# Part of each layer norm moved in front of the barrier between stages

### What is the reference?

```python
def _layernorm(x, axis=-1, eps=1e-05):
    m = jnp.mean(x, axis=axis, keepdims=True)
    v = jnp.var(x, axis=axis, keepdims=True)
    return (x - m) / jnp.sqrt(v + eps)
...
    x = x + jnp.tanh(g_xattn[0]) * _L0_xattn_ref(_layernorm(x, axis=-1), ctx_4096, ...)
    x = x + jnp.tanh(g_ffn[0]) * _L0_ffn_ref(_layernorm(x, axis=-1), ...)
...
    x = x + jnp.tanh(g_xattn[3]) * _L3_xattn_ref(_layernorm(x, axis=-1), ctx_4096, ...)
    x = x + jnp.tanh(g_ffn[3]) * _L3_ffn_ref(_layernorm(x, axis=-1), ...)
```

### Which lines change?

The eight `LayerNorm` objects are now made in `build`, and each stage gets its own (`ln`) and the next one's (`following`). At the end of a stage VectorE makes the statistics of tiles 0 to 2 between and behind the adds, with the aggregations of tiles 0 and 1, and GpSimd the inverse deviations of tiles 0 and 1. Behind the barrier VectorE makes the statistics of tile 3 and the aggregations of tiles 2 and 3 (`vector_rest`), GpSimd the other two inverse deviations. Feed-forward stages and the first one count their adds with a new semaphore `added`. In the second attention stage TensorE transposes ahead of piece 6 instead of piece 8. The two buffers of output weights of an attention stage swap roles by round (`self.G - 1 - r`), so that the last round doesn't lie in the buffer shared with the normed tiles.

```diff
@@ class LayerNorm
+    def vector_stats(self, dve, t):
         c = self.c
-        for t in range(NT + 1):
-            if t < NT:
-                dve.bn_stats(c.stats[:, t, :], c.x[:, t, :]).then_inc(self.stats_done, 1)
-            if t:
-                self.wait_stats(dve, self.STATS[t - 1])
-                dve.bn_aggr(c.meanvar[:, t - 1, :], c.stats[:, t - 1, :]).then_inc(self.stats_done, 1)
+        if t < NT:
+            dve.bn_stats(c.stats[:, t, :], c.x[:, t, :]).then_inc(self.stats_done, 1)
+        if t:
+            self.wait_stats(dve, self.STATS[t - 1])
+            dve.bn_aggr(c.meanvar[:, t - 1, :], c.stats[:, t - 1, :]).then_inc(self.stats_done, 1)
...
+    def vector_added(self, dve, t):
+        if t:
+            dve.wait_ge(self.added, self.added_before + t)
+            self.vector_stats(dve, t - 1)
+
+    def vector_rest(self, dve):
+        self.vector_stats(dve, NT - 1)
+        self.vector_stats(dve, NT)
+        self.vector_scale(dve)
+
+    def gpsimd(self, pool, tiles=range(NT)):
...
@@ gated_lora (the other feed-forward stages and the first stage in the same way)
             def _(pool):
-                ln.gpsimd(pool)
+                ln.gpsimd(pool, range(2, NT))
                 for i in (0, 2):
                     w.low(pool, i)
                 after.first_lo(pool)
+                following.gpsimd(pool, range(2))
...
-                ln.vector_norm(dve)
+                ln.vector_rest(dve)
...
                     dve.scalar_tensor_tensor(c.x[:, t, :], tmp[:, t, :], c.gates[:, 5:6], c.x[:, t, :],
-                                             ALU.mult, ALU.add)
+                                             ALU.mult, ALU.add).then_inc(following.added, 1)
+                    following.vector_added(dve, t)
...
@@ Attention
     def pe_next_piece(self, pe, p, ln):
 
+        if p == self.ln_piece:
+            ln.tensor_turn(pe)
         if p == 4 * 2:
-            ln.tensor_turn(pe)
             ln.wait_parts(pe)
         self.pe_piece(pe, p)
...
+        if self.Q - NT <= q < self.Q - 1 and h == GROUP - 1:
+            self.wait(dve, self.x_done, self.adds(q, h))
+            following.vector_stats(dve, t)
...
+        self.ln_piece = 6 if self.rope else 8
...
-                    self.gpsimd(pool, ln)
+                    ln.gpsimd(pool, range(2, NT))
+                    self.gpsimd(pool)
+                    following.gpsimd(pool, range(2))
```

More of the change, by code:

```diff
@@ L53, in __init__ @@
         self.norms = self.turns = self.chained = 0
+        self.streamed = 0
         self.chain_done = self.sem("chain_done")
@@ L84, with __init__ @@
 class LayerNorm:
-    def __init__(self, core, turn=True):
+    def __init__(self, core, turn=True, streamed=False):
         self.c, self.n, self.turns = core, core.norms, core.turns
@@ L96, in __init__ @@
             core.ln_sems = [core.sem(f"ln_{s}") for s in (
-                "stats_done", "rstd_done", "normed", "turned", "hi_done", "lo_done")]
-        self.stats_done, self.rstd_done, self.normed, self.turned, self.hi_done, self.lo_done = core.ln_sems
+                "stats_done", "rstd_done", "normed", "turned", "hi_done", "lo_done", "added")]
+        self.stats_done, self.rstd_done, self.normed, self.turned, self.hi_done, self.lo_done, self.added = \
+            core.ln_sems
+        self.added_before = NT * core.streamed
+        core.streamed += streamed
     def wait_stats(self, eng, k):
@@ L120, with vector_scale @@
     AGGR = [2 * t + 3 for t in range(NT - 1)] + [2 * NT]
-    def vector_norm(self, dve):
+    def vector_stats(self, dve, t):
         c = self.c
-        for t in range(NT + 1):
-            if t < NT:
-                dve.bn_stats(c.stats[:, t, :], c.x[:, t, :]).then_inc(self.stats_done, 1)
-            if t:
-                self.wait_stats(dve, self.STATS[t - 1])
-                dve.bn_aggr(c.meanvar[:, t - 1, :], c.stats[:, t - 1, :]).then_inc(self.stats_done, 1)
+        if t < NT:
[3 more added lines that the diff above has]
+            dve.bn_aggr(c.meanvar[:, t - 1, :], c.stats[:, t - 1, :]).then_inc(self.stats_done, 1)
+    def vector_scale(self, dve):
+        c = self.c
         self.wait_stats(dve, 2 * NT)
@@ L134, in vector_norm @@
                               ALU.subtract, ALU.mult).then_inc(self.normed, 1)
-    def gpsimd(self, pool):
+    def vector_norm(self, dve):
+        for t in range(NT + 1):
+            self.vector_stats(dve, t)
+        self.vector_scale(dve)
[6 more added lines that the diff above has]
+        self.vector_stats(dve, NT)
+        self.vector_scale(dve)
+    def gpsimd(self, pool, tiles=range(NT)):
         c = self.c
-        for t in range(NT):
+        for t in tiles:
             self.wait_stats(pool, self.AGGR[t])
@@ L170, in wait_parts, with setup_and_quant_product @@
         self.wait_lo(eng, DC)
-def setup_and_quant_product(nc, core, a, ctxT_raw):
+def setup_and_quant_product(nc, core, a, ctxT_raw, ln, following):
     c = core
     KT = SC // P
-    ln = LayerNorm(c, turn=False)
     loaded_x, loaded_small, loaded_ctxT = (c.sem(n) for n in ("loaded_x", "loaded_small", "loaded_ctxT"))
@@ L595, in pe_output @@
         three(pe, c.bank(self.wo_bank(q, h)), [o[0:HD, h * P:(h + 1) * P] for o in self.oT[q % 2]],
-              [w[0:HD, h, :] for w in self.wos[q // 4 % 2]], h == 0 or q < self.SCALED,
+              [w[0:HD, h, :] for w in self.wos[(self.G - 1 - q // 4) % 2]], h == 0 or q < self.SCALED,
               h == GROUP - 1 or q < self.SCALED)\
@@ L769, in act_split_wo @@
         heads = slice(2 * part, 2 * part + 2)
-        act.activation(self.wos[r % 2][0][0:self.HD, heads, :], self.wo_raw[0:self.HD, heads, :], ACT.Copy)\
+        act.activation(self.wos[(self.G - 1 - r) % 2][0][0:self.HD, heads, :], self.wo_raw[0:self.HD, heads, :], ACT.Copy)\
            .then_inc(self.wo_hi, 1)
@@ L949, in dve_output_low, with dve_add @@
         dve.tensor_tensor(low, made, high, ALU.subtract).then_inc(self.o_lo, 1)
-    def dve_add(self, dve, q, h):
+    def dve_add(self, dve, q, h, following):
         c, t = self.c, q % 4
@@ L962, in dve_add, with vector @@
                                  ALU.mult, ALU.add).then_inc(self.x_done, 1)
+        if self.Q - NT <= q < self.Q - 1 and h == GROUP - 1:
+            self.wait(dve, self.x_done, self.adds(q, h))
+            following.vector_stats(dve, t)
     def adds_at(self, s):
         return [(q, h) for q, h in self.heads_at(s) if h == GROUP - 1 or q < self.SCALED]
-    def vector(self, dve, ln):
-        ln.vector_norm(dve)
+    def vector(self, dve, ln, following):
+        ln.vector_rest(dve)
         if self.norm:
@@ L980, in vector @@
             for q, h in late[1:] if s % 4 == 0 and not self.rope else late:
-                self.dve_add(dve, q, h)
+                self.dve_add(dve, q, h, following)
             if 0 <= s < self.U:
@@ L1026, in pool_split_wo @@
         self.wait(pool, self.wo_hi, 2 * r + part + 1)
-        high, low = (w[0:self.HD, heads, :] for w in self.wos[r % 2])
+        high, low = (w[0:self.HD, heads, :] for w in self.wos[(self.G - 1 - r) % 2])
         pool.tensor_tensor(low, self.wo_raw[0:self.HD, heads, :], high, ALU.subtract).then_inc(self.wo_lo, 1)
@@ L1064, in pool_query_turn, with gpsimd @@
         pool.tensor_tensor(rows[:], rows[:], self.q_turn[t][:], ALU.add).then_inc(self.q_rows, 1)
-    def gpsimd(self, pool, ln):
-        ln.gpsimd(pool)
+    def gpsimd(self, pool):
         for s in range(-self.LEAD, self.END):
@@ L1144, in first_lo, with run @@
             self.pool_split_qkv(pool, 0, part)
-    def run(self, w_o, extra):
-        c, HD, KB, ln = self.c, self.HD, self.KB, LayerNorm(self.c)
+    def run(self, w_o, extra, ln, following):
+        c, HD, KB = self.c, self.HD, self.KB
         self.w_o = w_o
+        self.ln_piece = 6 if self.rope else 8
         self.ln_slot = 4 - self.LEAD
@@ L1203, in _ @@
                 def _(dve):
-                    self.vector(dve, ln)
+                    self.vector(dve, ln, following)
                 @block.tensor
@@ L1240, in wait, with lora_experts @@
         pe.wait_ge(self.lo_done, i + 1)
-def lora_experts(nc, core, a, after, ctxT_raw):
+def lora_experts(nc, core, a, after, ctxT_raw, ln, following):
     c, E, R, K = core, 8, 64, 128
     ctxT_hi, ctxT_lo = c.sem("ctxT_hi_done"), c.sem("ctxT_lo_done")
-    ln = LayerNorm(c)
     S = lambda n: c.sem(f"l0f_{n}")
@@ L1374, in _, with sparse_rows @@
                     last.then_inc(out_done, 1)
-def sparse_rows(nc, core, a, after):
+def sparse_rows(nc, core, a, after, ln, following):
     c, F, SP_, RANK = core, 1792, 32, 16
     BL, M = F // SP_, F // P
-    ln = LayerNorm(c)
     S = lambda n: c.sem(f"l1f_{n}")
@@ L1544, in _, with gated_lora @@
                         last.then_inc(out_used, 1)
-def gated_lora(nc, core, a, after):
+def gated_lora(nc, core, a, after, ln, following):
     c, E, R = core, 4, 8
     G = E * R + E
-    ln = LayerNorm(c)
     S = lambda n: c.sem(f"l2f_{n}")
```

(20 more changed lines are left out.)

### What did one profiled run look like?

The page is one execution under the profiler, slowest core; times in us unless marked ns, Lnnn a source line. Parts: engine busy times, 40 slices in busy tenths (PEclk is TensorE's granted clock), DMA queues, the critical chain, the costliest instruction groups (busy, mean ns, idle before and its releaser), DMA issues. The chain is left out here.

```text
span 1712.3 us, 27568 instructions
## 1 busy us (share of the span) xinstructions
PE 1551.4 (91%) x9560; PEld 929.5 (54%) x9560; DVE 1192.2 (70%) x2211; ACT 1085.3 (63%) x1934; POOL 999.1 (58%) x693
## 2 busy tenths in 40 slices
PE   3998999999999997888989999999976899999778
PEld 1475666666666643344545555555423777675333
DVE  7447778778787787764567776777744577779763
ACT  3368877778778773432487778777852476667261
POOL 2647867758677573443476667666542275656161
PEclk8999999999999999899999999999998999999888
DMA  5115646456464455502145454544441176565520
GB/s 212 37 53 127 157 84 158 109 128 152 89 158 104 98 126 108 199 0 91 47 112 140 116 134 104 136 115 99 103 97 62 47 155 132 109 123 119 148 86 25
DMA packets 245754, 188.30 MB, mean 110 GB/s; under 512 B 23744, under 2 KB 237120, under 8 KB 238320
## 3 DMA queue, kind: packets, MB, share of 16 engines
q1 hardware_dynamic: 236768, 146.17, 36.9%
q10 hardware_dynamic: 8848, 40.37, 7.4%
HBM read 76.35 MB, written 1.05 MB: 45 GB/s over the span
## 5 line engine op out<-in xcount | busy, mean ns | idle before, releaser
L1017 POOL TENSOR_TENSOR l1x_probs<-l1x_exp,l1x_probs 128x768 bf16<-128x768 f32 x128 | 233.3, 1826 | 97.4 <-ACT l1x_probs L726 97.3
L1017 POOL TENSOR_TENSOR l2x_probs<-l2x_exp,l2x_probs 128x512 bf16<-128x512 f32 x128 | 164.0, 1282 | 81.0 <-ACT l2x_probs L726 80.6
L718 ACT ACTIVATE l1x_exp<-psum,l1x_exp_bias,l1x_q_scale 128x768 f32<-128x768 f32 x128 | 126.5, 988 | 114.6 <-DVE l1x_exp_bias L908 113.4
L31 PE MATMUL psum<-round_weights_hi,context_T_hi 128*128 128x256 bf16 (+1 forms) x640 | 172.8, 270 | 11.7 <-PEq L1570 6.1
L1022 POOL TENSOR_TENSOR round_weights_lo<-round_weights,round_weights_hi 128x1024 bf16<-128x1024 f32 (+1 forms) x60 | 124.2, 2074 | 92.6 <-ACT round_weights_hi L759 92.6
L32 PE MATMUL psum<-round_weights_lo,context_T_hi 128*128 128x256 bf16 (+1 forms) x640 | 172.7, 270 | 0.0
L33 PE MATMUL psum<-round_weights_hi,context_T_lo 128*128 128x256 bf16 (+1 forms) x640 | 172.6, 270 | 0.0
L1017 POOL TENSOR_TENSOR l3x_probs<-l3x_exp,l3x_probs 128x768 bf16<-128x768 f32 x64 | 116.2, 1823 | 61.5 <-ACT l3x_probs L726 61.4
L718 ACT ACTIVATE l2x_exp<-l2x_exp,l2x_exp_bias 128x512 f32<-128x512 f32 x128 | 92.0, 719 | 89.2 <-DVE l2x_exp_bias L900 88.4
L726 ACT ACTIVATE l1x_probs<-l1x_exp 128x768 bf16<-128x768 f32 x128 | 136.7, 1068 | 1.0
L906 DVE TENSOR_REDUCE l1x_score_max<-psum 128x1 f32<-128x768 f32 x128 | 121.8, 952 | 11.8 <-PE psum L33 11.8
(11 more groups left out here) (387 smaller groups left out, 4763.7 us busy)
## 6 DMA issues: line engine op xcount, KB each, us to landing
l1x_pT<-l1x_prob_blocks SPq DMA_DIRECT2D x504, 96.0 KB, 2.3
l2x_pT<-l2x_prob_blocks SPq DMA_DIRECT2D x504, 64.0 KB, 2.0
l3x_pT<-l3x_prob_blocks SPq DMA_DIRECT2D x248, 96.0 KB, 2.3
round_weights<-l_qkv_dram ACTq DMA_DIRECT2D x12, 1536.0 KB, 6.8
l1x_wo_raw<-l_wo_dram ACTq DMA_DIRECT2D x7, 1024.0 KB, 4.8
l2x_wo_raw<-l_wo_dram ACTq DMA_DIRECT2D x7, 1024.0 KB, 5.6
round_weights<-l_qkv_dram SPq DMA_DIRECT2D x4, 1536.0 KB, 9.9
l3f_w_raw<-l_w_dram SPq DMA_DIRECT2D x6, 1024.0 KB, 12.4
```

The lines of the kernel that those rows point to most:

```text
L31: pe.matmul(out, lh, rh, start=first, stop=False)
L718: act.activation(E[:], E[:] if self.rope else c.ps[:, lo:hi], ACT.Exp, bias=self.bias[:, i:i + 1], scale=scale, accum_out=self.sums[:, i:i ...
L1017: pool.tensor_tensor(low, self.E[u % 3][:], high, ALU.subtract).then_inc(self.p_lo, 1)
```

### How fast was the old version?

| | us |
|---|---|
| median of 3 runs | 1715.87 |
| profiled execution | 1714.09 |
| its span | 1712.3 |
| TensorE matmul busy | 1551.4 (91%) |
| VectorE busy | 1192.2 (70%) |
| ScalarE busy | 1085.3 (63%) |
| GpSimd busy | 999.1 (58%) |
| 32 x `bn_stats` (L126), median of one | 0.668 |
| 32 x `bn_aggr` (L129), median of one | 0.166 |
| 32 x power (L143), median of one | 0.724 |

### What was predicted before the run?

Moved norm work removes nothing and pays only where engines in front had room and the norm behind was waited for. Costs and gains at seven barriers summed to +6.4 us, forecasting 1722 us, range 1715 to 1728.

### Faster or slower?

Run time stayed within half a per cent, up by 0.39%.

The changed kernel took 1720.95 us (median of 20 runs, 1717.27 to 1726.0) and the kernel before, run beside it, 1714.13 us (20 runs, 1711.49 to 1720.99). The ratio is 1.0039, with a 95% interval of 1.003 to 1.0049: 6.7 us slower by the ratio, 6.8 by the medians. The profiled execution took 1721.99 us, with a span of 1720.2 us.

A forecast was written before the change was run, and what follows sets the result against it.

The forecast's parts named there:

- a sum of gains and costs at the seven barriers: All seven barriers, in order: +2.75, +1.4, -0.5, +3.1, -2.2, +3.0, -1.2, or +6.4 us.
- one term of 2.1 us: Start of the last feed-forward stage: a gain of 2.1 us from its norm being ready sooner.
- another was too small: Start of the gated stage: a gain of 2.2 us, as its last normed tile waited for GpSimd.
- the tails of the product of layer 0, the sparse rows and the gated stage: Ends of these stages, adds back to back: moved passes, aggregations and second inverse deviation cost +3.1 us each.
- the first feed-forward stage, whose adds stand apart: End of the first feed-forward stage: its adds are spaced, so the moved work costs only +1.8 us.
- 0.35 us were to be won: Start of the first feed-forward stage: it waits for weights loaded behind the barrier, so only -0.35 us.
- the attention stages gain nothing at their start: Starts of attention stages: context products or the mask hold them, so 0 at second and third, about -0.4 us at first.
- the sparse rows gain 1.4 us at their start: Barrier from the first attention stage into the sparse rows: an earlier norm gains 1.4 us.
- the tails of the first and third attention stages lose 0.9 each: Ends of the first and third attention stages: the moved work costs +0.9 us each.
- The strongest way to be faster: Attention starts: VectorE, freed 2.2 us earlier, also sets their start, repaying most of three +3.1: about 1710 us.

### Why was the prediction right, and where its terms were off?

The forecast was 1722 us, by a sum of gains and costs at the seven barriers that came to 6.4 us on top of 1715.87. The kernel took 1720.95 us, 6.8 us more than the 1714.13 of the kernel before (ratio 1.0039, interval 1.003 to 1.0049). The direction rests on the mechanism that was forecast. That the sums agree within half a microsecond is in part luck: one term of 2.1 us didn't come as forecast, another was too small, and the clock of TensorE had no term.

The main cause: at four of the seven barriers (behind the product of layer 0, the first feed-forward stage, the sparse rows and the gated stage) the tail in front has no room behind the last add for the moved work, and what follows doesn't wait for the norm. With the move made at these four alone the kernel was 8.9 us slower than before (1.0052, interval 1.0035 to 1.0069). With it made at the other three alone it was 2.4 us faster (0.9986, interval 0.9972 to 0.9999). The two add up to 6.5 us, about the whole change. The powers on GpSimd are about 4.1 us of it: with only these put back behind the four barriers, the ratio fell from 1.0039 (1.003 to 1.0049) to 1.0015 (1.0004 to 1.0025). The rest is put down to the statistics passes: with the powers behind, the four tails were still 6.2 us longer than before, against 10.2 with the whole change. Two things aren't parted from this. TensorE's clock fell at the start of two attention stages with the powers in front, and stayed up with them behind. And the earlier place of the transposes in the second attention stage was never measured alone. The swapped output-weight buffers alone left the time as it was (1.0008, interval 0.9995 to 1.0022).

The steps, one by one:

- Forecast: the tails of the product of layer 0, the sparse rows and the gated stage grow by 3.1 us each. Near, a little less. In the gated stage the way from the first add to the last grew from 6.15 to 7.41 us and the way from the last add to the first statistics behind the barrier from 1.06 to 2.75, together 2.95 us; for the sparse rows it was 2.96 and for the first stage 2.6. The first stage as a whole took 34.1 to 34.2 us with the work in its tail and 31.0 to 32.0 without.
- Forecast: the first feed-forward stage, whose adds stand apart, grows by 1.8 us. Right: +1.70 (1.05 us from the last add to the statistics before, 2.75 after), since only what comes behind the last add counts. At this stage's own start 0.35 us were to be won, as its weights are loaded behind the barrier. Right: ScalarE's first weight conversion came 4.93 us behind the load's issue, against 5.30.
- Forecast: the attention stages gain nothing at their start, the first of them 0.4 us. Right for the second and third, wrong for the first. With the last normed tile 2.14 us sooner the transposes of the third attention stage started 6.22 us behind the barrier's first statistics, against 6.28: TensorE was in its context products. In the second, VectorE's wait for the mask grew from 2.10 to 5.24 us. In the first the transposes didn't come sooner but 1.67 us later (6.91 us behind the first statistics, against 5.24): TensorE had been idle for 2.79 us instead of 1.09, and its granted clock was 0.68 over the first 5.3 us instead of 1.00. The second attention stage began in the same way, after 4.07 us instead of 1.13. The forecast had put no term on the clock.
- Forecast: the gated stage gains 2.2 us at its start. The mechanism was right, the size too small. With the move at the three paying barriers alone it took 34.81 us where it was 37.64, 2.8 us less. The last normed tile was 2.14 us sooner, and TensorE's granted clock was 0.62 over the first 18 us of that stage, where it had been 0.53. In the traces of all seven kernels it was 0.53 or 0.54 with the norm as before and 0.62 to 0.72 with the early norm. That the clock gave the missing half microsecond is argued from this, not isolated.
- Forecast: the last feed-forward stage gains 2.1 us at its start. This step missed: it took the norm alone for what was waited for, but the load of the first expert's weights, issued behind the barrier and behind other loads, arrived at nearly the same time. That load had landed 10.09 us behind the stage's first load in the kernel before, and the weights' conversion started some 0.1 us later. After the change the load landed at 9.60 and the conversion started at 9.62, so about 0.6 us were won, and most of these because the load came sooner. The earlier norm ran into the load, as in the first feed-forward stage, where that had been foreseen. The stage's total fell by 1.68 us, but a kernel with its norm as before ran it in 90.63 us, below the 91.23 of the change, so the total is no measure of the gain.
- Forecast: the sparse rows gain 1.4 us at their start, and the tails of the first and third attention stages lose 0.9 each. Near, all three a little smaller: the first product behind the stage's small projection came 15.82 us behind the stage's first load, against 16.87, a gain of 1.05. (With the move at the three paying barriers alone and the clock at 1.00 instead of 0.66 from 10 to 15 us in, the stage took 117.03 us, and 119.02 in a second kernel with the same work there.) From the last low part of an output to the statistics behind the barrier the first attention stage took 8.43 us, against 7.64, and the third 8.41, against 7.99: losses of 0.79 and 0.42.

The three attention stages took 1.66, 1.01 and 1.94 us more in the trace of the whole change. Of these, 0.79 and 0.42 are the tails of the first and third; the rest wasn't in the forecast. In the second the mask landed later, and VectorE came to use it 0.99 us later than before. In the first stage the fall of the clock at its start may be part of the rest: the two traces that have it took 601.2 us each, the five without it 597.8 to 600.2. Otherwise these lengths vary between kernels that have the same work there: the third attention stage took 285.2 to 291.3 us in seven traces, 285.44 in one that has the move at its start. So it can't be laid to the change with certainty; in that trace it made up for the gain that the last stage didn't bring. The strongest way to be faster, that the attention stages repay the cost at their start and bring 1710 us, didn't come about. It didn't add up either: of the three barriers with a cost of 3.1 us only two lead into an attention stage, and paying back all 9.3 us would have left about 1713. The sum itself counts 3.0 for the barrier behind the gated stage, where 3.1 was said.

The gain of the paying part stays loosely known. A second kernel with the move at those three barriers, with the output-weight buffers in their old roles, measured 0.9992 (0.9976 to 1.0008), and the two intervals overlap. Their centres, 2.4 and 1.4 us, stand against the 4 to 5 us that the two first traces had suggested; the traces show 2.8 at the gated stage. In both traces 1.3 us of it were lost again early in the third attention stage, where the granted clock was 0.67 and 0.66 over 5 us against 1.00 before. How much of the rest is real stays open.

### What carries over to other kernels?

Work that is moved ahead of a barrier is paid at once if the engine that does it is the last to reach the barrier, and it is paid along its whole chain: here a 0.57 us power on another engine held everyone for 1 us. It is earned back only if what follows the barrier waits for this result and for nothing else, so look at each boundary for both: what idle time stands in front of the last add, and what would end the wait behind if this result were there (other products, a mask, a weight load). Here only one boundary of seven, from the second attention stage to the gated one, passed both tests in full. Look also at what an engine that only waits will do: with the barrier held longer, TensorE was idle for 2.79 instead of 1.09 us ahead of the first attention stage, its clock fell, and its 31st weight load came 1.7 us later.

### What did the runs show of the hardware that was not expected?

TensorE's clock fell at the start of two attention stages after idle times of 2.79 and 4.07 us (granted clock 0.68 over the first 5.3 us of each), where after 1.09 and 1.13 us it had stayed at 1.00. The Trainium skill, "TensorE: Matmul & The Clock Gate", section "Part 1: The HAM clock gate", puts such falls down to the idle time. Here the first product after the gap of 2.79 us still ran at 2.4 GHz (0.27 us), and the third, 0.22 us later, at 1.2 GHz (0.42 us).

The length of the idle time alone didn't decide it. With the powers put behind the four barriers, 3.07 us of idle time ahead of the second attention stage were followed by a granted clock of 1.00 over 5.3 us. And inside the third attention stage the same idle time of 1.95 us was followed by 1.00 over 5 us in the kernel before, and in the whole change, and by 0.67 and 0.66 in the two kernels with the move at the three paying barriers alone and 0.66 in the one with the powers behind.

The same load took quite different times from run to run of nearly the same program: the mask of the second attention stage landed 5.1 to 7.0 us after its issue, and the first weights of the last stage 5.3 to 7.9 us. Where a load lands last, this decides whether an earlier result is worth 0.6 us or 2.1.
